# Attention with a routed feed-forward: products of probabilities and values in pairs of steps

## The diff under test

The products of two successive steps are issued together, behind the second score (and its maxima item) of an odd step: at odd step t those of steps t-3 and t-2. The probabilities lie in two halves, each of one pair of steps (4 x 640 columns, packed), and ScalarE waits for a half to come free once for each pair. To make room the tanh of the gate goes into `xnT`, and a scratch of the routing into `ysb`.

```diff
-    RING = 3
-        probs = sb("probs", [P, RING, 4, 3 * P])
+        probs = sb("probs", [P, 2, 4 * 5 * P])
-        gtmp = sb("gtmp", [P, 2, QT * D])
+        def p_view(t):
+            kt = t % QT
+            w = s_width(kt)
+            o = 4 * s_width(kt - 1) if kt % 2 else 0
+            return probs[:, t // 2 % 2, o:o + 4 * w].rearrange("p (j q) -> p j q", j=4)
+
+        def gtmp(b):
+            return xnT[:, S * (b % 2):S * (b % 2) + S]
...
                     mm = nc.tensor.matmul(ps[32 * j:32 * j + 32, PV, P * lo:P * hi],
-                                          lhs_v(QT * b + kt, 4 * g + j), probs[:, t % RING, j, 0:P * (hi - lo)],
+                                          lhs_v(QT * b + kt, 4 * g + j), p_view(t)[:, j, :],
...
                         if more and j < PER_STEP:
                             maxima_item(first_item(t) + j)
-                if LAG <= t < STEPS + LAG and not FFN_AT <= t < FFN_AT + LAG:
-                    weighted(t - LAG)
+                    if j == 1 and t % 2 == 1 and LAG < t <= STEPS + 1 and t != FFN_AT + 1:
+                        weighted(t - LAG - 1)
+                        weighted(t - LAG)
...
-                if j == 0 and t >= RING:
-                    act.wait_ge(pv_done, t - RING + 1)
-                nc.scalar.activation(probs[:, t % RING, j, 0:P * (hi - lo)], ps[:, st_bank(n), 0:P * (hi - lo)],
+                if j == 0 and t % 2 == 0 and t >= 4:
+                    act.wait_ge(pv_done, t - 2)
+                nc.scalar.activation(p_view(t)[:, j, :], ps[:, st_bank(n), 0:P * (hi - lo)],
                                      ACT.Exp, scale=SCALE).then_inc(exp_done, 1)
...
-                    v = probs[:, t % RING, :, 0:P]
+                    v = p_view(t)[:, :, 0:P]
...
-                    v = probs[:, t % RING, :, w - P:w]
+                    v = p_view(t)[:, :, w - P:w]
```

More of the change, by code:

```diff
@@ L788, in routing @@
                 elif stage in (9, 10):
-                    picked = gtmp[:, 0, 0:NS * E].rearrange("p (j e) -> p j e", e=E)
+                    picked = ysb.rearrange("p r d -> p (r d)")[:, 0:NS * E].rearrange("p (j e) -> p j e", e=E)
                     table, of_tile = ((lng, tile_gain), (lnb, tile_bias))[stage - 9]
@@ L932, in _ @@
                         dve.wait_ge(gate_exp, b + 1)
-                        nc.vector.scalar_tensor_tensor(zb, gtmp[:, b % 2, :].rearrange("p (c d) -> p c d", d=D), 1.0,
+                        nc.vector.scalar_tensor_tensor(zb, gtmp(b).rearrange("p (c d) -> p c d", d=D), 1.0,
                                                        zb, ALU.add, ALU.mult).then_inc(gate_done[b], 1)
@@ L1151, in _ @@
                         act.wait_ge(gate_in, b + 1)
-                        nc.scalar.activation(gtmp[:, b % 2, :].rearrange("p (c d) -> p c d", d=D),
+                        nc.scalar.activation(gtmp(b).rearrange("p (c d) -> p c d", d=D),
                                              zrow[:, QT * b:QT * (b + 1), 0:D], ACT.Tanh, scale=0.5
```

## The computation

```python
def attn(x):                       # B, S = 4, 512; 16 heads of 8
    q, k, v = heads(Wq), heads(Wk), heads(Wv)
    attn = einsum('bhqd,bhkd->bhqk', q, k) * SCALE
    attn = where(abs(i - j) <= 128, attn, -inf)
    attn = softmax(attn)
    return einsum('bhqk,bhkd->bhqd', attn, v) ... @ Wo.T
xn = layernorm(x)
s = attn(xn)
g = silu(ffn(xn))                  # ffn: the expert of the largest affinity, norm, w1, relu, w2
return x + s * g
```

## Baseline

| what | value |
|---|---|
| time, median of 3 runs | 261.25 us (259.71 to 261.97) |
| the profiled execution's own time, its span | 261.29 us, 259.5 us |
| busy over the span: TensorE, its weight loads | 229.1 us (88%), 160.1 us (62%) |
| busy: VectorE, ScalarE, GpSimd | 182.6 us (70%), 177.9 us (69%), 129.5 us (50%) |
| first and last product with the values (L507) | 48.3 us, 249.7 us |
| TensorE busy in 80 to 100 us, and granted clock | 19.65 of 20 us, 1.00 |
| TensorE's share of the chain that ended last | 51% |

### One profiled run, no edit

One profiled execution on the slowest core, in us unless ns is written; L12 is line 12 of the kernel. 1 busy time (PEld: TensorE's weight loads), 2 busy tenths in 40 slices (PEclk: granted clock), 3 DMA queues, 4 the chain that ended last, 5 costly groups with the idle time before them and its releaser, 6 DMA issues.

```text
span 259.5 us, 5287 instructions
## 1 busy us (share of the span) xinstructions
PE 229.1 (88%) x1655; PEld 160.1 (62%) x1655; DVE 182.6 (70%) x439; ACT 177.9 (69%) x443; POOL 129.5 (50%) x174
## 2 busy tenths in 40 slices
PE   0596878899999999989989999989988999999961
PEld 0135446477656557556689999975666666674531
DVE  5869586979998776767676666676865687773612
ACT  8563335887857868668677767758764897788940
POOL 6495000433677677544135555545451955964620
PEclk9997686999999999999999999999997999999999
DMA  6931002285551649291001011116392010004101
GB/s 174 238 43 46 10 4 64 60 186 121 152 172 58 196 134 169 62 238 28 3 11 42 30 40 35 36 40 185 77 131 48 11 44 1 26 21 121 40 4 42
DMA packets 22086, 20.40 MB, mean 79 GB/s; under 512 B 2304, under 2 KB 17792, under 8 KB 22064
## 3 DMA queue, kind: packets, MB, share of 16 engines
q1 hardware_dynamic: 18112, 12.69, 22.8%
q10 hardware_dynamic: 2704, 4.87, 6.4%
q0 software_dynamic: 1248, 2.57, 3.2%
HBM read 9.74 MB, written 5.13 MB: 57 GB/s over the span
## 4 chain that ended last, share of the span: by engine, by line
PE 51%; DVE 19%; DMA 8%; issue 7%; ACT 6%; DVEq 5%; ACTq 1%; SPq 1%; POOL 0%
PE ps L492 13%; PE ps L507 11%; PE ps L471 11%; DMA qst<-mT 7%; DVE mneg L701 7%; DVEq L800 4%; DVE pool_ws L808 4%; PE ps L438 3%; ACT probs L993 2%; PE ps L434 2%; PE ps L542 2%; DMA xn<-in_x_dram 2%; PE ps L450 2%; PE ps L576 1%; PE ps L586 1%
## 5 line engine op out<-in xcount | busy, mean ns | idle before, releaser
L993 ACT ACTIVATE probs<-ps 128x256 f32<-128x256 f32 (+1 forms) x256 | 100.1, 442 | 43.2 <-PE ps L492 41.8
L701 DVE TENSOR_REDUCE mneg<-ps 128x1 f32<-128x384 f32 (+1 forms) x192 | 103.7, 596 | 30.9 <-PE ps L471 30.4
L492 PE MATMUL ps<-qst,kst 97*128 97x256 f32 (+1 forms) x256 | 90.5, 367 | 4.5 <-DMA qst<-mT 3.8
L471 PE MATMUL ps<-kst,qst 96*128 96x256 f32 (+1 forms) x256 | 72.0, 339 | 1.9 <-DVE mneg L701 1.6
L492 PEld LDWEIGHTS ps<-qst,kst 97*128 97x128 f32 x256 | 48.7, 194 | 40.3 <-ACT probs L993 20.1
L471 PEld LDWEIGHTS ps<-kst,qst 96*128 96x128 f32 x256 | 48.1, 202 | 10.6 <-DVE mneg L701 5.7
L1179 POOL TENSOR_SCALAR_AFFINE_SELECT probs<-probs 128x512 f32<-128x512 f32 x48 | 31.1, 648 | 45.8 <-ACT probs L993 45.4
L1185 POOL TENSOR_SCALAR_AFFINE_SELECT probs<-probs 128x512 f32<-128x512 f32 x48 | 30.6, 638 | 38.8 <-ACT probs L993 38.8
L507 PE MATMUL ps<-probs,vp 128*32 128x256 f32 (+1 forms) x512 | 47.7, 448 | 0.5 <-ACT oT L1002 0.3
L1190 POOL DMA_INDIRECT f_dram<-ysb,dest x23 | 22.9, 995 | 26.1 <-DVE ysb L818 26.1
L576 PE MATMUL ps<-pool_ws 128*128 128x128 f32 x184 | 25.0, 279 | 1.4 <-DVE zT L833 0.8
(11 more groups left out here) (123 smaller groups left out, 221.3 us busy)
## 6 DMA issues: line engine op xcount, KB each, us to landing
wall<-in_w_ffn_dram ACTq DMA_DIRECT2D x8, 514.0 KB, 3.8
qst<-qhl SPq DMA_DIRECT2D x84, 32.0 KB
kst<-khl SPq DMA_DIRECT2D x9, 256.0 KB, 5.9
xn<-in_x_dram SPq DMA_DIRECT2D x8, 256.0 KB, 3.4
z_dram<-pool_ws SPq DMA_DIRECT2D x1, 1483.5 KB, 11.9
pool_ws<-z_dram SPq DMA_DIRECT2D x1, 1483.5 KB, 7.5
zrow<-f_dram SPq DMA_DIRECT2D x4, 256.0 KB, 3.5
out_dram<-zT SPq DMA_DIRECT2D x3, 256.0 KB, 2.9
```

The costliest lines, as they stand in the source:

```text
L471: mm = nc.tensor.matmul(ps[:, SM + n % RINGS, w * i:w * (i + 1)], qst[0:96, r, j, P * qt:P * (qt + 1)], kst[0:96, b % 2, g, P * lo:P * hi] ...
L492: nc.tensor.matmul(ps[:, st_bank(n), 0:P * (hi - lo)], kst[0:97, b % 2, g, P * kt:P * (kt + 1)], qst[0:97, u % QRING, j, P * lo:P * hi], s ...
L701: nc.vector.tensor_reduce(dst, src, AX.X, ALU.max, negate=True).then_inc(s_max, 1)
L993: nc.scalar.activation(probs[:, t % RING, j, 0:P * (hi - lo)], ps[:, st_bank(n), 0:P * (hi - lo)], ACT.Exp, scale=SCALE).then_inc(exp_done, 1)
```

## Measured

The edit cost 2.6% of the run time.

266.91 us median of 4 runs (265.76 to 268.87), against 261.41 us (259.71 to 261.97) for the kernel before: ratio 1.026, interval 1.021 to 1.031. Slower, by 5.5 us. The granted clock differs from run to run: medians are of all runs of a kernel, ratios of its faster runs alone, and where the saving is weighed, stretches are compared whose clock is 1.00 in both traces.

A forecast was written before the change was run, and what follows sets the result against it. TensorE was taken as the limit for about 20 of 31 pairs: 20 x 0.34 = 6.8 us saved, less 1 us for new waits, other terms zero, giving 255.5 us, between 251.0 and 260.5.

The forecast's parts named there:

- TensorE is the limit in the middle of the attention: Attention, 80 to 130 and 200 to 220 us: TensorE sets the pace, in the latter busy for all 20.00 us.
- A visit to the products costs 0.34 us beyond its columns, and half the visits fall away: TensorE's products with the values: 62 visits become 31, saving at most 10.5 us, 6.8 us where TensorE is the limit.
- New waits cost 1 us: Odd-step products sooner after their masks, and faster scores running into transfers of the maxima: 1 us off the gain.
- ScalarE's 20% of slack: ScalarE in the attention, busy 16.03 of 20.00 us between 200 and 220 us: said to speak against the slower outcome.
- the way to slower: A pair blocks TensorE 1.5 us, three score banks feed ScalarE 1.2: about 264 us; slower by over 1% given 0.11.
- The two waits that it named: On TensorE: odd-step products waiting for masks, and scores waiting for transfers of the maxima; 1 us together.
- No other term: The ring in two halves and the moved buffers: put at zero, exponentials' scores always coming behind the product freeing their buffer.

## Review

### Why the prediction was wrong

The forecast was 255.5 us; the kernel took 266.91, against 261.41 before. It rested on four steps.

1. *TensorE is the limit in the middle of the attention.* Right for the quiet part of the kernel before: with exponentials and maxima cut to 128 columns (which leaves out part of the softmax), eight steps of its second half, at clock 1.00 throughout, took 18.95 us instead of 19.05. The whole kernel fell from 260.24 to 252.92 us, so other stretches did hang on these two.

2. *A visit to the products costs 0.34 us beyond its columns, and half the visits fall away.* Right in mechanism and nearly in size: in eight quiet steps four visits fewer save 1.56 us of TensorE's time, 0.39 each, some 12 us over 31 pairs as an estimate. The Trainium skill, "TensorEngine Tiling (Array Packing)", section "Key Properties", says that a change of tiling mode drains TensorE. The trace agrees in that every visit costs more than its columns: the products of two steps, in column groups of 32, took 1.21 us to the next score in one visit, and 1.35 us in two, with a second entry on top. The number format changes as well, from float32r scores to float32 products, and no run separates the two.

3. *New waits cost 1 us, and ScalarE's 20% of slack refutes the way to slower.* This is the step that failed. The two waits that it named did not grow: TensorE's weight loads waited 1.9 us for masks, 2.2 before, and its scores 3.9 us for transfers of the maxima, 3.8 before. What happened is the rival that it had named and set aside: a visit without scores longer than the three banks last from which ScalarE takes them. 1.74 us pass between the starts of two scores around a pair; three exponentials of 0.39 us are 1.2 us; ScalarE stood idle for 1.36 and 1.28 us behind two pairs in a row. Its slack is an average; there it lay in these lumps, and could not be used behind them, since TensorE, which had become quicker between visits, may run only three scores ahead. In the eight quiet steps the gaps ahead of scores and maxima rose by the 1.56 us saved, and the time stayed at 19.05 us. The ring of scores between TensorE and ScalarE accounts for some 0.9 us of them: with exponentials alone cut to 128 columns the same steps took 18.16 us with pairs; with maxima alone cut, 19.01. Another 0.6 us, which the forecast had at nothing, remain with short exponentials: without a visit between two steps six scores follow a score directly, and each starts 0.1 us late. Why they do was not tested. The rival's price of about 264 us was also added up wrongly: 31 times 0.5 us, less the 10.5 us that all visits could save, gives some 266 us. That this lies near the measured 266.91 is luck, as the waits in the traces are not 0.5 us for every pair.

4. *No other term.* Putting the ring in two halves and the moved buffers at nothing held: with these alone the kernel took 260.12 us, against 260.24 for the kernel before beside it. But the net loss itself was missed, as neither TensorE's waits for banks of maxima nor its clock stood in the sum. In one unit (four steps) of the first half TensorE waited 1.1 us for a bank of maxima while VectorE had routing and normalisation ahead of them; the granted clock then fell to 0.50 (1.2 GHz), the pair of products took 2.29 instead of 1.21 us (2.08 in a second trace), and the unit 13.0 us (12.8) instead of 9.9. With the maxima alone cut short the wait and the fall of the clock were gone and the unit took 9.57 us. Another wait for maxima, 1.02 us where it had been 0.2, came where the scores take over the banks of the maxima. Elsewhere the lower clock lasted longer in one trace (12.01 us for a unit) and not in the other (9.41 us).

The main cause of the measured 5.5 us is therefore the pairing itself, with rings of three banks, and not what came with it: with the products taken one step at a time again, and halves, waits and buffers left as changed, the kernel took 260.12 us, against 260.24 for the kernel before. The place is not the main cause either: with the pair at the end of the step it took 264.38 us, against the same 260.24. With other rings pairing can be the faster form: with four banks for scores and two for maxima the kernel took 275.46 us with pairs and 286.21 with single visits. By the estimate from the quiet steps pairing saves some 12 us on visits; in those steps the gaps return all of it, and longer waits for banks of maxima, with the lower clock behind some of them, make the net loss. How the 5.5 us divide between waits and clock is not settled: a second trace of the changed kernel, with less time at the lower clock, came from a run only 2.3 us above the kernel before, but another run with as high a mean clock (0.967) took 265.76 us, and has no trace.

### What to carry to other kernels

Here a block of work that feeds neither of the waiting consumers did harm once it was longer than what the ring ahead of one of them holds. Compare the gap between two starts for one consumer (here 1.74 us) with banks times the time of one item (1.2 us), not with the consumer's mean slack. Where it is longer, joining two such blocks saves on the producer and can lose as much at the ring. Test it by making one consumer's work shorter at a time: if the joined form gains from one and not from the other (here 18.16 and 19.01 us, from 19.05), the ring of the first is the limit. Look too at what the joining brings side by side elsewhere: here scores behind scores cost 0.6 us of the 1.56 saved.

### What the runs showed of the hardware

With a wait of 1.1 us in a stretch with other short pauses came the lower clock, in both traces of the changed kernel, and the products behind it took 2.29 and 2.08 us against 1.21; where that wait was gone (with maxima cut short), or was 0.58 us (with exponentials cut short) or 0.90 us (with the pair at the end of the step), the clock of the unit stayed at 1.00. The Trainium skill, "TensorE: Matmul & The Clock Gate", section "A second HAM failure mode: psum-queue depth-cycling", tells of a kernel whose brief pauses between groups of matmuls let the clock go up and down; the trace agrees. Not every such wait was followed by it. Where the scores take over the banks of the maxima, TensorE waited 1.02 and 1.03 us in the two traces and the clock of the unit stayed at 1.00; with the pair at the end of the step it waited 1.01 us there, and the clock of that unit was 0.82. Behind a wait for the transfer of maxima of 2.7 and 2.8 us a unit took 12.01 us in one trace, at a mean clock of 0.76, and 9.41 us at 1.00 in the other.

A score of 256 columns took 0.12 us from start to start with a maximum on either side, and two scores in a row 0.32 us, with the exponential that they need long done.
